# Wl loaded in column halves behind Wk, both folds of Wk summed row by row, and the bias rows loaded earlier

### What does this kernel compute?

```python
def attn(x, ...):                     # x is the layer-normed input, (16, 2048, 1024); 16 heads of 64
    q = x @ Wq + bq
    k = (x @ Wk + bk) @ Wl + bl
    v = (x @ Wv + bv) @ Wl + bl
    return softmax(q k^T / 8) v  @ Wo + bo
def ffn(x, ...):                      # top 2 of 6 routed experts of rank 16, and one shared
    return x @ base_W.T + base_b + shared(x) + routed(x)
x = x + layernorm(attn(layernorm(x)))
x = x + layernorm(ffn(layernorm(x)))
```

### What does the change do?

The left half of each chunk of Wl's rows is loaded next to the chunk of Wk, and the right halves behind all of them, with a semaphore each. `fold_rows` adds up either half of `wkl` in all eight banks, chunk by chunk; it replaces `fold_first` and, for Wk, `fold_group`. The two bias columns and the first two layer norms come behind it. The load of `bo` and `base_b` moves from the start of the feed-forward filler, on ACT's queue, to the end of slice 2 of the second sequence, on SP's queue.

```diff
--- before.py
+++ after.py
@@ -188,7 +188,7 @@
 
         qc = P.new("qc")
         qw = {n: P.new("q_" + n) for n in ("wq0", "wq1", "wvTa", "wvTb", "wo", "bw", "fk", "fr", "fy")}
-        qrow = [P.new("qrow%d" % i) for i in range(NCH)]
+        qrow = [P.new("qrow%d" % i) for i in range(2 * NCH)]
         qx = [P.new("qx%d" % i) for i in range(6)]
         qkq = [P.new("qkq%d" % i) for i in range(4)]
         qvo = [P.new("qvo%d" % i) for i in range(4)]
@@ -220,7 +220,9 @@
         w_row = []
         for k in range(NCH):
             P.dma("G", qrow[k], wkT_sb[:, k, :], dw["wkT"][k * 128:(k + 1) * 128, :])
-            w_row.append(P.dma("G", qrow[k], wl_sb[:, k, :], dw["wl"][k * 128:(k + 1) * 128, :]))
+            w_row.append(P.dma("G", qrow[k], wl_sb[:, k, 0:512], dw["wl"][k * 128:(k + 1) * 128, 0:512]))
+        for k in range(NCH):
+            w_row.append(P.dma("G", qrow[NCH + k], wl_sb[:, k, 512:D], dw["wl"][k * 128:(k + 1) * 128, 512:D]))
         w_tok["bkv"] = P.dma("G", qw["fk"], bkvb[:], dbcols[:, 8:24])
         for i, n in enumerate(("wvTa", "wvTb")):
             w_tok[n] = P.dma("G", qw[n], wvT_sb[:, 4 * i:4 * i + 4, :],
@@ -505,24 +507,25 @@
                               lambda k: wl_sb[:, k, h * 512:(h + 1) * 512], NCH, evict,
                               lambda: w_row + ([w_tok["wvTa"], w_tok["wvTb"]] if n == "v" else []))
 
-        def fold_first():
+        def fold_rows(h):
 
             toks = []
             for k in range(NCH):
-                def mm(t, k=k, lo=0, hi=NCH):
-                    for i in range(lo, hi):
-                        r = t.matmul(bank(i), wkT_sb[:, k, i * 128:(i + 1) * 128], wl_sb[:, k, 0:512],
-                                     start=(k == 0), stop=(k == NCH - 1))
-                    return r
-                P.wait("T", w_row[k])
-                if k < NCH - 1:
-                    P.run("T", mm)
-                else:
-                    for i in range(NCH):
-                        toks.append(P.op("T", lambda t, i=i: mm(t, NCH - 1, i, i + 1)))
+                P.wait("T", w_row[h * NCH + k])
+                for i in range(NCH):
+                    if k == 0:
+                        P.wait("T", bfree[i])
+
+                    def mm(t, k=k, i=i):
+                        return t.matmul(bank(i), wkT_sb[:, k, i * 128:(i + 1) * 128],
+                                        wl_sb[:, k, h * 512:(h + 1) * 512], start=(k == 0), stop=(k == NCH - 1))
+                    if k < NCH - 1:
+                        P.run("T", mm)
+                    else:
+                        toks.append(P.op("T", mm))
             for i in range(NCH):
-                bfree[i] = ev_copy(ev_eng(), wkl_sb[:, i, 0:512], bank(i), toks[i])
-                w_tok.setdefault("wkl0", []).append(bfree[i])
+                bfree[i] = ev_copy(ev_eng(), wkl_sb[:, i, h * 512:(h + 1) * 512], bank(i), toks[i])
+                w_tok.setdefault("wkl%d" % h, []).append(bfree[i])
 
         def fold_bias(n, h):
 
@@ -537,7 +540,7 @@
                         r = t.matmul(pa[:, mo:mo + 1], wl_sb[:, k, o:o + 128], bkvb[:, c0 + k:c0 + k + 1],
                                      start=(k == 0), stop=(k == NCH - 1))
                 return r
-            tok = P.op("T", mm, w_row, w_tok["bkv"], bfree[b])
+            tok = P.op("T", mm, w_row if h else w_row[:NCH], w_tok["bkv"], bfree[b])
             o = c0 + 4 * h
             ev = P.op("V", lambda v: v.tensor_tensor(bklc[:, o:o + 4], pa[:, 0:4],
                                                      bcols[:, 24 + 4 * h:28 + 4 * h], ALU.add), tok, c_tok)
@@ -548,13 +551,11 @@
             ln0(t + 2)
             tr_in(ln_of[0, t], t // 4, t % 4)
 
-        fold_first()
-        fold_bias("k", 0)
-        for i in range(NCH):
-            run(fold_group("k", wkT_sb, wkl_sb, i, 1))
-            if i > 5:
-                ln0(i - 6)
-        fold_bias("k", 1)
+        fold_rows(0)
+        fold_rows(1)
+        for i in range(2):
+            fold_bias("k", i)
+            ln0(i)
         for g in range(2 * NCH):
             run(fold_group("v", wvT_sb, wvl_sb, g % NCH, g // NCH))
             if g % 4:
@@ -660,6 +661,8 @@
                     qs.insert(i, [(0.0, lambda t=t: in1_ln(t), None)])
             ones += qs
             ones.append([(0.0, lambda f=f: xfm_free.__setitem__(f, pe_done()), None)])
+            if sl == 2:
+                ones.append([(0.0, lambda: load_rows(), None)])
 
         need = {}
         fold_end()
@@ -708,12 +711,14 @@
         z_out, z_half = {}, []
         fb_tok = {}
 
+        def load_rows():
+
+            P.dma("Y", qw["fy"], bo_t[:], bcast_row(drows, 0), xfm_free[4])
+            fb_tok["rows"] = P.dma("Y", qw["fy"], bb_t[:], bcast_row(drows, 1), xfm_free[4])
+
         def ffn_begin():
 
             fb_tok["a1"] = [pe_done()] + [v for v in kq_free if v] + [v for v in vo_free if v]
-            t1 = P.dma("S", qw["fy"], bo_t[:], bcast_row(drows, 0), fb_tok["a1"])
-            t2 = P.dma("S", qw["fy"], bb_t[:], bcast_row(drows, 1), fb_tok["a1"])
-            fb_tok["rows"] = t2
             for i in range(2):
                 P.op("V", lambda v, i=i: v.memset(lg[i][:, 6:8], -1e30))
                 w_tok["lgpad"] = P.op("V", lambda v, i=i: v.memset(gt[i][:, 22:24], -1.0))
```

### Where does the old version spend its time?

How to read it: one execution, slowest core, us unless ns; L and a number is a source line. 1 busy time by engine, 2 the same in 40 slices (tenths; PEclk the granted TensorE clock), 3 DMA queues, 4 the chain that set the end, 5 groups by cost and what they waited for, 6 DMA issues and landing times.

```text
span 1415.2 us, 43939 instructions; the slowest of 8 cores (1410.1 to 1415.2 us)
## 1 busy us (share of the span) xinstructions
PE 1319.1 (93%) x17392; PEld 818.9 (58%) x17392; DVE 703.6 (50%) x1679; ACT 1042.2 (74%) x1138; POOL 428.1 (30%) x590
## 2 busy tenths in 40 slices
PE   4999999999999999999988999989999999999883
PEld 1456666666666576665645555655555555556551
DVE  0552443323333323232224666676767766667666
ACT  0457777777777777777767888887888788887651
POOL 3220111000000101000004555554565555555633
PEclk9999999999999999999999999999999999999998
DMA  9950112202020210123842122312213221212011
GB/s 139 238 147 6 54 30 73 65 19 56 15 62 20 50 38 26 24 80 64 123 112 79 54 76 77 120 40 91 76 45 115 76 74 56 91 69 76 32 62 45
DMA packets 65977, 98.90 MB, mean 70 GB/s; under 512 B 30080, under 2 KB 41728, under 8 KB 65264
## 3 DMA queue, kind: packets, MB, share of 16 engines
q1 hardware_dynamic: 56656, 81.99, 18.3%
q0 software_dynamic: 8832, 13.06, 6.6%
q10 hardware_dynamic: 288, 1.05, 0.2%
HBM read 76.56 MB, written 32.57 MB: 77 GB/s over the span
## 4 chain that ended last, share of the span: by engine, by line
PE 79%; DVE 7%; issue 5%; ACT 4%; DMA 2%; POOL 2%; DVEq 0%; ACTq 0%; POOLq 0%
PE fb L377 35%; PE sc L1117 17%; PE av L1149 15%; ACT p_sb L1134 4%; PE fb L429 4%; PE sc L377 2%; DMA wl_sb<-wl 2%; DVE gt L891 1%; DVE x L807 1%; PE fb L848 1%; PE fb L771 1%; PE av L377 1%; PE sc L1119 1%; DMA bb_t<-rows 1%; PE fb L322 1%
## 5 line engine op out<-in xcount | busy, mean ns | idle before, releaser
L1134 ACT ACTIVATE p_sb<-sc 128x1024 bf16<-128x1024 f32 x1024 | 991.0, 1021 | 267.7 <-PE sc L1119 264.7
L1149 PEld LDWEIGHTS av<-v_sb,p_sb 128*128 128x128 bf16 x8192 | 321.7, 98 | 97.0 <-issue 2.5
L1117 PE MATMUL sc<-q_sb,k_sb 64*128 64x256 bf16 (+1 forms) x2176 | 331.4, 266 | 15.8 <-ACT p_sb L1134 14.4
L1149 PE MATMUL av<-v_sb,p_sb 128*128 128x65 bf16 x8192 | 340.6, 193 | 0.0
L1119 PE MATMUL sc<-q_sb,k_sb 64*128 64x256 bf16 (+1 forms) x2176 | 333.6, 267 | 0.6 <-issue 0.6
L1117 PEld LDWEIGHTS sc<-q_sb,k_sb 64*128 64x128 bf16 x2176 | 150.0, 94 | 83.5 <-issue 47.4
L264 POOL TENSOR_SCALAR rsa<-sta 128x1 f32<-128x1 f32 x32 | 7.2, 226 | 527.8 <-DVE sta L259 392.7
L1119 PEld LDWEIGHTS sc<-q_sb,k_sb 64*128 64x128 bf16 x2176 | 146.6, 94 | 0.0
L377 PE MATMUL fb<-wo_sb,ut 128*128 128x512 bf16 x496 | 137.1, 383 | 4.9 <-DVE gt L885 3.7
L377 PE MATMUL fb<-bw_sb,x3fm 128*128 128x512 bf16 x480 | 136.0, 384 | 1.0 <-DVE x3fm L249 0.9
L377 PE MATMUL fb<-xfm,wq_sb 128*128 128x512 bf16 x512 | 129.5, 381 | 0.0
(11 more groups left out here) (178 smaller groups left out, 1466.5 us busy)
## 6 DMA issues: line engine op xcount, KB each, us to landing
xst<-x SPq DMA_DIRECT2D x64, 512.0 KB, 4.8
out<-y_sb SPq DMA_DIRECT2D x31, 512.0 KB, 3.0
urow<-u_scr SPq DMA_DIRECT2D x30, 256.0 KB, 4.8
u_scr<-u SPq DMA_DIRECT2D x64, 64.0 KB, 2.2
q_scr<-kq SPq DMA_DIRECT2D x32, 128.0 KB, 2.1
q_sb<-q_scr SPq DMA_DIRECT2D x4, 1024.0 KB, 8.1
u_scr<-u_sb SPq DMA_DIRECT2D x7, 512.0 KB, 3.2
wkT_sb<-wkT POOLq DMA_DIRECT2D x8, 256.0 KB, 14.3
```

The source lines that it names most:

```text
L1117: t.matmul(sc[slot][:, ci * w:(ci + 1) * w], k_sb[0:64, j, c * 128:(c + 1) * 128], qa[0:64], start=True, stop=True, tile_position=(0, 0))
L1134: exp_tok[g] = P.op("S", lambda a: a.activation(ps[:], sc[slot][:], AF.Exp, bias=-SHIFT, scale=1.0), tok, av_tok.get(g - 4))
L1149: r = t.matmul(av[u % 2][:, o:o + 65], ps[:, p0:p0 + 128], v_sb[:, j, c * 130 + h * 65:c * 130 + (h + 1) * 65], start=(s == 0 and h == 0 a ...
```

### How long did it take before?

| | before |
|---|---|
| time, median of 3 runs | 1417.14 us (1416.58 to 1481.97) |
| the profiled execution's own time | 1416.75 us |
| its span, slowest core (core 5) | 1415.2 us (cores 1410.1 to 1415.2) |
| PE busy in the span | 1319.1 us (93%) |
| ACT busy in the span | 1042.2 us (74%) |
| PE busy, 9 to 33 us | 15.38 of 24 us |
| PE busy, 33 to 50 us | 16.60 of 17 us |
| PE busy, 59 to 87 us; DMA share there | 26.05 of 28 us; 0.92 |
| PE busy, 722 to 735 us; granted clock there | 6.71 of 13 us; 0.78 |
| PE busy, 735 to 745 us; granted clock there | 9.41 of 10 us; 0.95 |
| PE busy, 777 to 790 us; granted clock there | 12.58 of 13 us; 1.00 |

### What did the forecast say?

TensorE was taken to set the end at both places, nearly always busy in the loop its losses pass through. Start 1.8, middle wait 6.3 and clock 0.6 sum to 8.7 us, so 1408.4 us, 1403 to 1414 in 8 cases of 10.

### Did it help?

The kernel needs nearly the same time, 0.29% less.

| | before | after |
|---|---|---|
| time, median of 15 runs each | 1419.97 us (lowest 1416.29) | 1413.64 us (lowest 1412.57) |
| ratio after to before | | 0.9971, 95% interval 0.9962 to 0.9981 |
| span of the slowest core, profiled execution | 1415.2 us | 1411.3 us (core 4) |

The kernel became faster by 0.29% (0.19 to 0.38), about 4.1 us of 1417; 8.7 us had been forecast.

The account below looks back on a forecast made before the run.

Parts of the forecast that it names:

- The middle: Before the feed-forward's first transposes: the earlier bias-row load removes TensorE's 6.3 us stall, plus 0.6 us of clock.
- 6.3 us for TensorE's wait behind the bias rows: Before the feed-forward's first transposes: TensorE stands while VectorE holds two banks awaiting bias rows; removing this gives 6.3 us.
- 0.6 us for the clock that fell behind it: After the middle's stall: the granted clock fell behind it, counted as another 0.6 us to gain.
- The attention rows had landed in time: First feed-forward transposes: near 726.6 us the attention rows they read should just have landed without the other loads.
- The start: Up to the Wv fold: TensorE ready some 7 us earlier, but wvT's landing allows at most 2.1 us, counted as 1.8.
- 1.8 us: Gain counted at the start, below the 2.1 us limit because input tiles keep the DMA engines near full there.
- behind the same bytes: Load queue at the start: wvT's second half keeps its place, so it still lands at 48.7 us.
- The strongest way to the other side: Half rows land wvT 5 us later and the middle's stall becomes a wait for attention rows; then 1420 us.
- the smaller pieces in the queue that binds the start: Start's load queue: half rows are smaller pieces, so wvT lands 5 us later.
- a new wait in the middle: Before the feed-forward: the stall on bias rows only turns into a wait for the attention rows.

### Why was the prediction wrong?

**The measured outcome and its main cause.** The change gains 4.1 us (ratio 0.9971). All of it comes from loading the bias rows earlier: with that alone the kernel was faster by 6.4 us (ratio 0.9955, interval 0.9942 to 0.9968). The new order of Wl and of the folds gives none of the time it seems to free: alone it measured 1.0004 (0.9994 to 1.0013), and in the profile of the full change the attention loop starts 2.4 us later than before on the median core. The difference between the full change and the rows alone, 0.0016 of 1417 us or 2.3 us, is of the same size, but the two intervals overlap a little, so that cost is read from the profiles and not shown by the time.

**The middle: right in mechanism, about right in size.** The forecast took 6.3 us for TensorE's wait behind the bias rows and 0.6 us for the clock that fell behind it. The 6.9 us lie within the 4.5 to 8.2 us that loading the rows earlier gave alone. Of the two terms only the wait is shown: from the feed-forward's first transposes to the last store the median core took 679.65 us before and 679.15 us after, and 677.4 us in the run that kept the wait and changed the start alone, so the 0.6 us for the clock can't be told from the spread. The 6.3 us were read on one core, though. Over the eight cores the wait was 4.1 to 6.8 us, 5.4 on average, and the stretch from the loop's start to the feed-forward's first transposes shortened by 4.8 us on the median core. The attention rows had landed in time, as foreseen: in the full change no wait took the place of the one removed.

**The start: the step that failed.** Behind its work on Wk, TensorE multiplies Wv and Wl (the Wv fold), for which it needs Wv transposed (wvT), loaded in two halves. The forecast counted 1.8 us from the difference between 50.8 us, when the Wv fold began before, and 48.7 us, when the second half of wvT landed. It took wvT as the one limit behind TensorE, and held its landing fixed because it stands "behind the same bytes". The runs showed no gain in place of the 1.8 us: 1.0004 in time for the new start alone, and an attention loop that starts 1.2 to 2.6 us later by the medians. Three things account for it:

- *Another limit lay right behind.* Two groups into the Wv fold stand the transposes of the first input tile. The tile is asked for only when the first half of wvT lands, at 40.3 us before the change, needs 8 us to land and 5.2 us of layer norm, and where TensorE stands ready its transposes begin some 0.4 us behind the norm: 53.9 us. Before, they began at 53.95 us. So at most about 0.2 us was to be had, whatever TensorE did earlier. The run in which the Wv fold waited for the first half of wvT alone shows it: the fold started 4.5 us earlier than in the full change, TensorE then stood for 3.4 to 6.1 us before the first transposes, which came at 54.3 us on the median core, and the time was no better (0.9975 against 0.9971).
- *The same bytes in smaller pieces took longer.* The second half of wvT landed 2.1 us later on the median core (50.3 against 48.2 us), and the first tiles were asked for 1.6 us later with it (41.8 against 40.3). Over three executions with whole rows and five with halves the second half landed at 47.4 to 48.2 and at 48.7 to 50.3 us. The traces put this down to the size of the packets and not to the eight more issues ahead of it: from 5 to 40 us the DMA engines were full in both kernels, but they moved 157 to 161 GB/s before and 150 to 155 after, and two packets of 1 KB took 244 to 260 ns where one of 2 KB took 220 to 226 (1.9 us in all by estimate). The Trainium skill ("DMA: Bandwidth & Descriptors", Specifications) gives 512 bytes as the least transfer for line rate; the half rows lie above it, at 1 KB in bf16, and the trace still shows the loss for these casting loads, so here the measurement decides.
- *Standing still cost clock.* TensorE stood for 3 to 5 us before the Wv fold, and the granted clock from 50 to 55 us was 0.50 to 0.66 on the eight cores, where it was 1.00 before. The first 16 matmuls of the Wv fold took 5.17 us instead of 3.61 on the slowest cores. With that wait filled by 16 products that nothing uses, the clock stayed at 1.00 on all cores, but the time did not move beyond its interval (0.9969 against 0.9971), since the input tile then held TensorE: on all eight cores the first transposes began 0.36 to 0.39 us behind the tile's layer norm. The Trainium skill ("TensorE: Matmul & The Clock Gate", Part 1) says that an idle TensorE drops to 1.2 GHz; the trace agrees, as 0.50 of 2.4 GHz is that level.

These are not additive: each moves when TensorE is ready or when the tile is, and the later of the two counts. Of the 2.0 us by which the first transposes came later in the full change, the later tile makes 1.1 us and the low clock of TensorE the rest. The profile had the first in plain sight, in the load of x that waits for the first half of wvT, and in VectorE's 1.9 us of waits for tiles.

**The strongest way to the other side.** It named both halves of what went wrong, the smaller pieces in the queue that binds the start and a new wait in the middle. The first came true at 2 us, not 5. The second did not come in the full change. In the run with unused products in TensorE's wait before the Wv fold it came in part: there TensorE waited 0.3 to 2.6 us for the attention rows on five of the eight cores.

**What stays open.** No run asked for the input tiles earlier, without the wait for the first half of wvT, so what the freed time of TensorE would be worth then is not known. Nor is the cost of the new start in device time: the medians of the loop's start say 1.2 to 2.6 us, the interval of the new start alone allows from 0.8 us gained to 1.8 us lost.

### What carries over to other kernels?

Work that is taken from in front of a wait is worth only the distance to the next arrival, and there may be several: list every load that the next few instructions of the engine need, with its landing and the work between landing and use, and take the latest, not the one that the chain of waits names. Here it was about 0.2 us away. And where DMA binds the start, cutting the rows of a load in two so that one half comes sooner can put off everything that stands behind it in the queue, here by about 2 us.

Where a wait for a small load at a phase boundary stops TensorE, the load can go as early as its bytes are free: here 1 MB of broadcast rows, moved 80 us ahead, was worth more than the whole reordering.

### What did the runs show of the hardware?

Behind a gap of 3 to 5 us in TensorE's work, with long stretches of full work on both sides, the granted clock fell (to 0.50 on cores 1, 3, 6 and 7 over 50 to 55 us, to 0.61 to 0.66 on the others), and the run with the gap filled kept 1.00. Loads that cast f32 to bf16 moved 157 to 163 GB/s a core in packets of 2 KB (kernel before, rows moved alone, Wl's rows whole) and 150 to 160 with a part of them in packets of 1 KB (full change and three runs with the halves), with the 16 engines full from 5 to 40 us in all; in the kernels before and after a packet of 2 KB took 220 to 226 ns and one of 1 KB 122 to 130. The eight cores also differ more than the effects sought here: the wait on the bias rows was 4.1 us on one and 6.8 us on another of the same chip in the same execution, so a row of the slowest core alone is a poor measure of a term.
